# A two-layer graph network on one core: the node norm of a unit as centring and product instead of a shift and eight column operations

## The chip, the core and the metric

The kernel runs on one core of a Trainium2 chip. The metric is the device time of one execution in microseconds; the median of several executions counts. The engines are TensorE (PE, matrix products, with its weight loads as PEld), VectorE (DVE), ScalarE (ACT), GpSimd (POOL, which here issues all gathers and scatters) and SyncE (SP, which issues plain transfers). They run their own instruction streams and meet in semaphores.

## What is computed

Node features x (100,000 x 64, float32) and 25,000 edges (src, dst), sorted by dst. A pre-norm attention layer over the edges comes first, then a pre-norm layer pair of SAGE type:

```python
edge_index = jnp.stack([src, dst])
h = jnp.maximum(_layernorm(x, axis=-1), 0.0)
x = x + _L0_gnn_ref(h, Wq, Wk, Wv, edge_index)          # attention, summed by segment
h = jnp.maximum(_layernorm(x, axis=-1), 0.0)
x = x + _L1_gnn_ref(h, edge_index, edge_attr, W1l, b1, W1r, W2l, b2, W2r)

def _layernorm(x, axis=-1, eps=1e-05):
    m = jnp.mean(x, axis=axis, keepdims=True)
    v = jnp.var(x, axis=axis, keepdims=True)
    return (x - m) / jnp.sqrt(v + eps)

def _sage_conv(x, src, dst, Wl, b, Wr, n_nodes):
    agg = mean of x[src] by dst (0 where a node has no edge)
    return agg @ Wl + b + x @ Wr
# _L1_gnn_ref: h = relu(_sage_conv(x, ..., W1l, b1, W1r)); out = _sage_conv(h, ..., W2l, b2, W2r)
```

The change touches the second layer norm, of all nodes, whose relu is taken later.

## The kernel before

The program has three phases. The first (to about 890 us) makes the attention sums of the edges, 49 rounds of 4 tiles of 128 edges. The second (to about 1520 us) adds them to x, stores the result x1 in DRAM, and scatters the aggregates of the first SAGE layer. The third, the node phase, is the one that the change touches.

The node phase works on 98 units of 1,024 nodes: 128 partitions x 8 rows (R8) x 64 columns, 512 elements per partition. Per unit s:

- SP loads x1 into xa (12 buffers) and the aggregates into the first half of cat (4 buffers, NB).
- DVE, node_statistics(s): eight bn_stats (L673), the negated double mean (L677), and the sum of squares (L681 to L688), which raises ssq_ready.
- ACT, node_rsqrt: Ln and Exp give rstd.
- DVE, node_norm(s): the shift (L818) and eight tensor_scalar with two column scalars (L823) write the normed rows into the second half of cat, and raise cat_ready.
- PE transposes cat in two groups (L1100), ACT copies them with a relu (L996), PE multiplies by W1 (L1118), ACT adds the bias with a relu (L990), PE multiplies by W2 (L1131). Its transposes, W1 and W2 are three stages that run a group apart.
- DVE, output(s): adds x1 to the product in PSUM (L830) and raises y_read.

The DVE loop is written out by hand: in step s come node_statistics(s + 2), output(s - 1), the message of an edge round, its comparison, and node_norm(s + 2). The 49 edge rounds are spread over the steps from s = 21 on (EDGE_AT): DVE makes their scaled messages in three bf16 parts (L845, L847, L848) and the comparison matrices (L837), PE sums (L1152), and DVE totals (L854) into a ring of eight buffers.

POOL has one stream for the phase: 108 gathers of aggregates (27 batches ahead, L482); a wait for the stores of the first 24 units, which are written directly; 49 rounds of four scatters with accumulation into out (L493), each of which waits for its sums and for the landing of the round before, with two more gathers behind each of the first 44; then 37 adds of kept units into out (L580). SP loads aggregates no more than seven rounds ahead of POOL (round_begun).

A DVE instruction that needs the result of the one before waits on vector_step; link issues an instruction and waits for it, mark only counts it.

Of the kernel before, what the change touches and what calls it, by code (L numbers as in the profile page):

```python
# [6 lines left out]
N, E, D, HEADS, HID = 100000, 25000, 64, 4, 128  # L7
HD = D // HEADS
P = 128
# [17 lines left out]
NB = 4  # L27
# [21 lines left out]
R8 = 8  # L49
# [5 lines left out]
NX = 12  # L55
# [12 lines left out]
def gnn_kernel(nc, x, src, dst, Wq, Wk, Wv, W1l, b1, W1r, W2l, b2, W2r, out):  # L68
    fp32, bf16, i32 = mybir.dt.float32, mybir.dt.bfloat16, mybir.dt.int32
    ALU, ACT, AX = mybir.AluOpType, mybir.ActivationFunctionType, mybir.AxisListType  # L70
    V, A, T = nc.vector, nc.scalar, nc.tensor

    ctx = ExitStack()
    with ctx:  # L74
        def sb(name, shape, dt=fp32):
            return ctx.enter_context(nc.sbuf_tensor(name, shape, dt))
# [4 lines left out]
        def sem(name):  # L81
            return ctx.enter_context(nc.semaphore(name))

        def two(make, name, *shape):
            return [make(f"{name}{n}", *shape) for n in range(2)]
# [111 lines left out]
        mean2 = sb("mean2", [P, ROWS])  # L197
# [2 lines left out]
        ssq2 = sb("ssq2", [P, ROWS])  # L200
        logv = sb("logv", [P, ROWS])
        rstd = sb("rstd", [P, ROWS])
        shift = sb("shift", [P, R8])
        both_r = two(sb, "both_r", [P, TILES])
        half_r = two(sb, "half_r", [P, TILES])
        weight = sb("weight", [P, TILES, HEADS])
# [25 lines left out]
        xa = [area[:, n * HALF:(n + 1) * HALF].rearrange("p (r d) -> p r d", d=D) for n in range(NX)]  # L232
        cat = [area[:, (NX + 2 * n) * HALF:(NX + 2 * n + 2) * HALF].rearrange("p (r e d) -> p r e d", e=2, d=D) for n in range(NB)]
# [18 lines left out]
        v_step, a_step = sem("vector_step"), sem("scalar_step")  # L252
# [25 lines left out]
        cat_ready, y_read, msg_ready = sem("cat_ready"), sem("y_read"), sem("messages_ready")  # L278
        catT_done, catT_copied, g_done, g_ready, w2_done = sem("catT_done"), sem("catT_copied"), sem("g_done"), sem("g_ready"), sem("w2_done")
# [18 lines left out]
        def bcast(col, inner):  # L298
            return col.unsqueeze(len(col.shape)).broadcast_to([*col.shape, inner])
# [11 lines left out]
        def node_group(s, q):  # L311
            return 2 * s + len([a for a in EDGE_AT if a < s]) + q
# [286 lines left out]
        def _(dve):  # L599
            steps = 0  # L600

            def mark(ins):
                nonlocal steps
                ins.then_inc(v_step, 1)
                steps += 1
                return steps

            def link(ins):
                dve.wait_ge(v_step, mark(ins))
# [35 lines left out]
            for n in (1, 2):  # L645
                link(V.scalar_tensor_tensor(out=b2sel[:], in0=b2part[:, n, :], scalar=ident[0:3, n:n + 1], in1=b2sel[:],
                                            op0=ALU.mult, op1=ALU.add))
# [14 lines left out]
            def target(b):  # L662
                dve.wait_ge(same_done, b + 1)
                if SAGE > b >= NB:
                    dve.wait_ge(scattered, 64 * (b - NB + 1))
                key = keys_f[:, b, :]
                link(V.scalar_tensor_tensor(out=pushed[:], in0=count[:], scalar=1.0, in1=key[:, TILES:], op0=ALU.is_gt, op1=ALU.mult))
                to = sum_row[b % NB][:] if b < SAGE else dst_row[:, b - SAGE, :]
                V.tensor_tensor(to, pushed[:], key[:, 0:TILES], ALU.add).then_inc(row_ready, 1)

            def deviations(of, n, negative=False):
                for r in range(n):
                    ins = V.bn_stats(stats[:, r, :], of[:, r, :])  # L673
                link(ins)
                even, odd = stats[:, 0:n, 0:3], stats[:, 0:n, 3:6]
                if negative:
                    V.scalar_tensor_tensor(out=mean2[:, 0:n], in0=even[:, :, 1], scalar=-1.0, in1=odd[:, :, 1],  # L677
                                           op0=ALU.mult, op1=ALU.subtract).then_inc(mean_ready, 1)
                else:
                    V.tensor_tensor(mean2[:, 0:n], even[:, :, 1], odd[:, :, 1], ALU.add)  # L680
                landed = mark(V.tensor_tensor(diff[:, 0:n], even[:, :, 1], odd[:, :, 1], ALU.subtract))  # L681
                V.tensor_tensor(ssq2[:, 0:n], even[:, :, 2], odd[:, :, 2], ALU.add)
                dve.wait_ge(v_step, landed)
                link(V.scalar_tensor_tensor(out=diff[:, 0:n], in0=diff[:, 0:n], scalar=float(D // 4), in1=diff[:, 0:n], op0=ALU.mult, op1=ALU.mult))

            def statistics(of, n, negative=False):
                deviations(of, n, negative)
                V.tensor_tensor(ssq[:, 0:n], ssq2[:, 0:n], diff[:, 0:n], ALU.add).then_inc(ssq_ready, 1)  # L688

            def centre(of, to, n):  # L690
                return V.scalar_tensor_tensor(out=to, in0=bcast(mean2[:, 0:n], D), scalar=-0.5, in1=of, op0=ALU.mult, op1=ALU.add)
# [89 lines left out]
            for i in range(ROUNDS):  # L781
# [26 lines left out]
                compare(b)  # L808
                target(b)

            def node_statistics(s):
                dve.wait_ge(x1_in[s % NX], 16 * (s // NX + 1))
                dve.wait_ge(rstd_ready, OUT + s)
                statistics(xa[s % NX], R8, True)

            def node_norm(s):
                dve.wait_ge(rstd_ready, OUT + s + 1)
                link(V.scalar_tensor_tensor(out=shift[:], in0=mean2[:, 0:R8], scalar=0.5, in1=rstd[:, 0:R8],  # L818
                                       op0=ALU.mult, op1=ALU.mult))
                if s >= NB:  # L820
                    dve.wait_ge(catT_done, node_group(s - NB, 1) + 1)
                for r in range(R8):
                    ins = V.tensor_scalar(cat[s % NB][:, r, 1, :], xa[s % NX][:, r, :], rstd[:, r:r + 1], shift[:, r:r + 1], ALU.mult, ALU.add)  # L823
                ins.then_inc(cat_ready, 1)

            def output(s):
                dve.wait_ge(w2_done, node_group(s, 1) + 1)
# [32 lines left out]
            for s in range(2):  # L860
                node_statistics(s)
                node_norm(s)
            for s in range(ALL):
                e = edge_behind(s - 2)
                if e is not None:
                    total(e)
                if s + 2 < ALL:
                    node_statistics(s + 2)
                if s:
                    output(s - 1)  # L870
                e = edge_behind(s - 1)
                if e is not None:
                    message(e)
                e = edge_behind(s)
                if e is not None:
                    equal(e)
                if s + 2 < ALL:
                    node_norm(s + 2)
# [325 lines left out]
```

## Time and profile before

| | us |
|---|---|
| runs | 2278.16, 2279.05, 2280.99 |
| median | 2279.05 |
| profiled execution | 2282.81 |
| its span | 2281.1 |

| engine | busy us | share | instructions |
|---|---|---|---|
| PE | 1371.1 | 60% | 7723 |
| DVE | 1444.0 | 63% | 6315 |
| ACT | 790.7 | 35% | 2160 |
| POOL | 1764.9 | 77% | 1425 |

The span runs from the first to the last instruction. Busy shares are means over three phases with different limits, so they are to be read per stretch. Issue time between instructions doesn't count as busy. PEclk is the granted clock of TensorE as a share of 2.4 GHz.

### The profile page before, as it was taken

What the parts mean: (1) busy time and instruction counts of PE and PEld (TensorE: products, weight loads), DVE (VectorE), ACT (ScalarE), POOL (GpSimd) and SP (SyncE); (2) the same over time, 40 slices, a digit from 0 to 9 for tenths busy, and PEclk for the clock granted to TensorE, in tenths of its full rate; (3) what the DMA queues carried; (4) which work ended last, traced back from release to release, by engine and by line L of the source; (5) the groups of instructions that cost most, each with busy time, mean ns of one, the idle gap of its engine ahead of it and who ended that gap; (6) DMA issues with size and microseconds to landing.
All of it is one profiled execution on the core that took longest, in us unless ns stands there. A gap on an engine that the chain in (4) does not pass through costs nothing. (4 is left out here: it accounts for less than half of the span.)

```text
span 2281.1 us, 29073 instructions
## 1 busy us (share of the span) xinstructions
PE 1371.1 (60%) x7723; PEld 1053.3 (46%) x7723; DVE 1444.0 (63%) x6315; ACT 790.7 (35%) x2160; POOL 1764.9 (77%) x1425
## 2 busy tenths in 40 slices
PE   2466666666667672533333333329999999997730
PEld 1344444444445442533333333326677777776520
DVE  4366555556655554865655656638899999998520
ACT  2556552222222221322222222215555555554420
POOL 7778777777777776888888888867778778787673
PEclk9878777888888875555555555559999999999875
DMA  8944344444444454856566666446665566565489
GB/s 318 347 99 110 88 102 96 102 99 102 111 101 102 99 145 114 242 161 177 156 175 160 176 162 169 109 90 182 176 146 116 120 121 117 118 120 112 72 160 187
DMA packets 307939, 322.63 MB, mean 141 GB/s; under 512 B 210786, under 2 KB 215144, under 8 KB 307778
## 3 DMA queue, kind: packets, MB, share of 16 engines
q1 hardware_dynamic: 177986, 229.54, 30.3%
q0 software_dynamic: 115088, 65.25, 23.9%
q10 hardware_dynamic: 14704, 26.00, 3.6%
q8 instruction: 63, 1.03, 0.2%
q14 instruction: 98, 0.80, 0.1%
HBM read 175.74 MB, written 144.91 MB: 141 GB/s over the span
## 5 line engine op out<-in xcount | busy, mean ns | idle before, releaser
L1021 PE MATMUL bank<-parts,same 128*128 128x64 f32 x980 | 220.5, 422 | 395.8 <-DVE same L657 395.8
L482 POOL DMA_INDIRECT places<-in_x,places x352 | 342.4, 973 | 108.6 <-issue 98.4
L1021 PEld LDWEIGHTS bank<-parts,same 128*128 128x128 f32 x980 | 212.7, 331 | 403.6 <-ACT parts L977 403.6
L493 POOL DMA_INDIRECT agg_sums<-sums,dst_row x196 | 315.6, 1610 | 68.5 <-issue 58.9
L493 POOL DMA_INDIRECT att_sums<-sums,sum_row x196 | 309.9, 1581 | 69.1 <-issue 58.2
L1118 PE MATMUL bank<-catT,w 128*128 128x512 f32 x490 | 263.1, 619 | 10.0 <-ACT catT L996 9.2
L1131 PEld LDWEIGHTS bank<-w2r,gT 128*128 128x128 f32 x1568 | 206.0, 193 | 90.5 <-issue 76.6
L482 POOL DMA_INDIRECT big<-agg_sums,src_key x196 | 191.7, 978 | 62.0 <-issue 56.7
L482 POOL DMA_INDIRECT places<-att_sums,src_key x196 | 191.1, 975 | 61.9 <-issue 52.7
L673 DVE BATCH_NORM_STATS2 stats<-places 128x6 f32<-128x64 f32 x548 | 78.0, 211 | 248.1 <-DMA places<-in_x,places 248.1
L1063 PE MATMUL bank<-big 128*128 128x391 bf16 x392 | 150.4, 384 | 123.7 <-DVE big L745 120.3
L1131 PE MATMUL bank<-w2r,gT 128*128 128x64 f32 x1568 | 200.5, 271 | 0.0
L657 DVE SCALAR_TENSOR_TENSOR same<-key_row,keys_f,bank 128x128 f32<-128x128 f32 (+3 forms) x392 | 190.8, 541 | 13.5 <-DMA key_row<-key_dram 13.2
L996 ACT ACTIVATE catT<-bank 128x512 f32<-128x512 f32 x245 | 144.7, 591 | 151.8 <-PE bank L1100 151.7
L493 POOL DMA_INDIRECT out<-sums,dst_row x100 | 160.4, 1604 | 42.1 <-issue 38.1
L823 DVE TENSOR_SCALAR area<-area,rstd,shift 128x64 f32<-128x64 f32 x784 | 187.1, 342 | 3.6
L493 POOL DMA_INDIRECT out<-same,dst_row x96 | 153.6, 1600 | 42.8 <-issue 40.7
L1021 PE MATMUL bank<-places,same 128*128 128x68 f32 x980 | 144.2, 313 | 63.4 <-DVE places L713 63.4
L990 ACT ACTIVATE gT<-bank,b1c 128x512 f32<-128x512 f32 x245 | 167.7, 685 | 39.2 <-PE bank L1118 33.9
L1021 PEld LDWEIGHTS bank<-places,same 128*128 128x128 f32 x980 | 137.0, 225 | 72.6 <-DVE places L713 72.3
L1049 PE MATMUL bank<-big 128*128 128x392 bf16 x392 | 102.9, 441 | 103.7 <-ACT big L939 80.3
L785 DVE TENSOR_SCALAR z_inv<-places 128x16 f32<-128x16 f32 x49 | 11.6, 236 | 229.2 <-DMA places<-att_sums,src_key 229.2
(142 smaller groups left out, 2890.4 us busy)
## 6 DMA issues: line engine op xcount, KB each, us to landing
att_sums<-places SPq DMA_DIRECT2D x49, 552.5 KB
area<-att_sums SPq DMA_DIRECT2D x49, 544.0 KB, 4.6
agg_sums<-places SPq DMA_DIRECT2D x49, 520.0 KB, 3.0
key_row<-key_dram ACTq DMA_DIRECT2D x98, 256.0 KB
x_dram<-area SPq DMA_DIRECT2D x49, 512.0 KB, 2.7
area<-x_dram SPq DMA_DIRECT2D x98, 256.0 KB, 4.2
area<-agg_sums SPq DMA_DIRECT2D x98, 256.0 KB, 3.5
area<-in_x SPq DMA_DIRECT2D x48, 512.0 KB, 3.4
```

What stands on the lines that cost most here:

```text
L482: pool.indirect_dma_start(out=to, out_offset=None, in_=table, in_offset=bass.IndirectOffsetOnAxis(ap=row, axis=0)).then_inc(s, 16)
L493: pool.indirect_dma_start(out=table, out_offset=bass.IndirectOffsetOnAxis(ap=row_of(j), axis=0), in_=values[:, j, :], in_offset=None, comp ...
L657: ins = V.scalar_tensor_tensor(out=same[b % 2][:, pieces(j):pieces(j + 1)], in0=key_row[b % 2][:, 0:w], scalar=keys_f[:, b, j:j + 1], in1= ...
L673: ins = V.bn_stats(stats[:, r, :], of[:, r, :])
L823: ins = V.tensor_scalar(cat[s % NB][:, r, 1, :], xa[s % NX][:, r, :], rstd[:, r:r + 1], shift[:, r:r + 1], ALU.mult, ALU.add)
L990: A.activation(gT[g % 2][:], G[g % 2], ACT.Relu, bias=b1c[:, 0:1]).then_inc(g_ready, 1)
L996: A.activation(catT[g % 2][:], CATT[:, g % 2, :], ACT.Relu).then_inc(catT_copied, 1)
L1021: ins = T.matmul(to[:, i * width:(i + 1) * width], same[b % 2][:, pieces(j) + i * P:pieces(j) + (i + 1) * P], values[:, j, :], start=(j == ...
L1049: ins = T.matmul(HIST[:, h, 0:HI + 1], low[i % 2][:, t, h * P:(h + 1) * P], high[i % 2][:, t, :], start=(c == 0), stop=(c == COLS - 1))
L1063: T.matmul(HIST[:, c % 2, 0:HI], one, hist_hi[:, h, :], start=(h == 0), stop=False)
L1118: T.matmul(G[g % 2], w1[:], catT[g % 2][:], start=True, stop=True).then_inc(g_done, 1)
L1131: ins = T.matmul(to[:, o:o + D], gT[g % 2][:, t * P:(t + 1) * P], w2r[:], start=not direct, stop=not direct or (q == 1 and t == 3))
```

## The change

Behind the statistics of a unit (now without the negation, so mean2 holds the double mean) DVE writes x - mean2 / 2 into cat, in one scalar_tensor_tensor of 8 x 64 elements by the helper centre, which the edge rounds use too. Ahead of it stands the wait for the transposes of the unit four before, whose buffer it writes. node_norm then multiplies the tile in place by rstd, broadcast along the columns, in one tensor_tensor. The shift tensor goes.

```diff
+            def node_h(s):
+                return cat[s % NB][:, :, 1, :]
+
+            centred = {}
+
             def node_statistics(s):
                 dve.wait_ge(x1_in[s % NX], 16 * (s // NX + 1))
                 dve.wait_ge(rstd_ready, OUT + s)
-                statistics(xa[s % NX], R8, True)
+                statistics(xa[s % NX], R8)
+                if s >= NB:
+                    dve.wait_ge(catT_done, node_group(s - NB, 1) + 1)
+                centred[s] = mark(centre(xa[s % NX], node_h(s), R8))

             def node_norm(s):
                 dve.wait_ge(rstd_ready, OUT + s + 1)
-                link(V.scalar_tensor_tensor(out=shift[:], in0=mean2[:, 0:R8], scalar=0.5, in1=rstd[:, 0:R8],
-                                       op0=ALU.mult, op1=ALU.mult))
-                if s >= NB:
-                    dve.wait_ge(catT_done, node_group(s - NB, 1) + 1)
-                for r in range(R8):
-                    ins = V.tensor_scalar(cat[s % NB][:, r, 1, :], xa[s % NX][:, r, :], rstd[:, r:r + 1], shift[:, r:r + 1], ALU.mult, ALU.add)
-                ins.then_inc(cat_ready, 1)
+                dve.wait_ge(v_step, centred[s])
+                V.tensor_tensor(node_h(s), node_h(s), bcast(rstd[:, 0:R8], D), ALU.mult).then_inc(cat_ready, 1)
```

In the kernel of the change all lines stand one lower up to the norm (L673 becomes L672), and those behind it three higher (L830 becomes L833). The streams of the other four engines are the same instruction for instruction; only that of DVE differs.

DVE in a step without an edge round, before: statistics of unit s + 2 (L673 to L688), residual add of unit s - 1 (L830), shift and columns of unit s + 2.

```order
L673 BN_STATS stats<-area 128x6 x8
L677 SCALAR_TENSOR_TENSOR mean<-stats 128x8
L681 TENSOR_TENSOR diff<-stats 128x8
L682 TENSOR_TENSOR ssq<-stats 128x8
L684 SCALAR_TENSOR_TENSOR diff<-diff 128x8
L688 TENSOR_TENSOR ssq<-ssq,diff 128x8
L830 TENSOR_TENSOR area<-area,bank 128x512
L818 SCALAR_TENSOR_TENSOR shift<-mean,rstd 128x8
L823 TENSOR_SCALAR area<-area,rstd,shift 128x64 x8
```

The same step in the changed kernel:

```order
L672 BN_STATS stats<-area 128x6 x8
L679 TENSOR_TENSOR mean<-stats 128x8
L680 TENSOR_TENSOR diff<-stats 128x8
L681 TENSOR_TENSOR ssq<-stats 128x8
L683 SCALAR_TENSOR_TENSOR diff<-diff 128x8
L687 TENSOR_TENSOR ssq<-ssq,diff 128x8
L690 SCALAR_TENSOR_TENSOR area<-mean,area 128x8x64
L833 TENSOR_TENSOR area<-area,bank 128x512
L827 TENSOR_TENSOR area<-area,rstd 128x8x64
```

The centring (L690) stands between the sum of squares and the residual add, the product (L827) where shift and columns stood.

DVE in a step with an edge round, before, from the sum of squares on: residual add, message (L845 to L848), comparison (L837), norm, and the total of a round (L854).

```order
L688 TENSOR_TENSOR ssq<-ssq,diff 128x8
L830 TENSOR_TENSOR area<-area,bank 128x512
L845 TENSOR_TENSOR parts<-bank,cnt_inv 128x256
L847 TENSOR_TENSOR parts<-parts 128x256
L848 TENSOR_TENSOR parts<-parts 128x256
L837 TENSOR_SCALAR same<-key_row,keys_f 128x128
L837 TENSOR_SCALAR same<-key_row,keys_f 128x256
L837 TENSOR_SCALAR same<-key_row,keys_f 128x384
L837 TENSOR_SCALAR same<-key_row,keys_f 128x512
L818 SCALAR_TENSOR_TENSOR shift<-mean,rstd 128x8
L823 TENSOR_SCALAR area<-area,rstd,shift 128x64 x8
L854 TENSOR_REDUCE sums<-bank 128x256
```

And in the changed kernel:

```order
L687 TENSOR_TENSOR ssq<-ssq,diff 128x8
L690 SCALAR_TENSOR_TENSOR area<-mean,area 128x8x64
L833 TENSOR_TENSOR area<-area,bank 128x512
L848 TENSOR_TENSOR parts<-bank,cnt_inv 128x256
L850 TENSOR_TENSOR parts<-parts 128x256
L851 TENSOR_TENSOR parts<-parts 128x256
L840 TENSOR_SCALAR same<-key_row,keys_f 128x128
L840 TENSOR_SCALAR same<-key_row,keys_f 128x256
L840 TENSOR_SCALAR same<-key_row,keys_f 128x384
L840 TENSOR_SCALAR same<-key_row,keys_f 128x512
L827 TENSOR_TENSOR area<-area,rstd 128x8x64
L857 TENSOR_REDUCE sums<-bank 128x256
```

The message and the comparison have one operation of 512 elements ahead of them that was not there, and one behind them in place of nine.

## Rows read from the trace of the kernel before

**Rows 1.** Windows: busy us (count) per engine, PEclk, DMA share, GB/s

```profile
1524.00:1661.00 137.00, 130.98 (x768) 89.55 (x768) 111.43 (x572) 71.20 (x153) 102.91 (x108) 0.97 0.65 176
1665.00:2130.00 465.00, 417.15 (x2849) 325.48 (x2848) 415.39 (x1790) 230.39 (x462) 373.04 (x266) 0.97 0.59 117
2130.00:2176.00 46.00, 42.48 (x272) 32.07 (x271) 36.61 (x187) 24.59 (x52) 29.75 (x19) 0.97 0.48 78
2179.00:2248.00 69.00, 11.18 (x70) 8.57 (x70) 4.13 (x13) 6.72 (x11) 57.73 (x37) 0.61 1.03 200
```

**Rows 2.** Timeline, 1659 to 1677 us: start, length, engine, line; idle before

```profile
1659.60 0.95 POOL L482 DMA_INDIRECT big<-agg_sums,src_key  x1 [0.30 <-issue]
...
1661.20 0.34 SPq L432 DMA_DIRECT2D out<-area  x1
...
1664.98 1.63 POOL L493 DMA_INDIRECT out<-sums,dst_row  x1 [4.43 <-issue]
...
1675.90 1.76 POOL L493 DMA_INDIRECT out<-sums,dst_row  x1 [0.91 <-issue]
```

**Rows 3.** Timeline, the last rounds and the first add

```profile
2137.43 1.55 POOL L493 DMA_INDIRECT out<-same,dst_row  x1 [2.29 <-issue]
...
2141.53 0.95 DVE L854 TENSOR_REDUCE sums<-bank 128x256 f32<-128x768 f32 x1
...
2167.93 1.55 POOL L493 DMA_INDIRECT out<-sums,dst_row  x1 [2.33 <-issue]
...
2173.52 1.57 POOL L493 DMA_INDIRECT out<-sums,dst_row  x1 [0.30 <-issue]
...
2179.00 1.55 POOL L580 DMA_INDIRECT out<-places,chunk_row  x1 [3.92 <-issue]
```

**Rows 4.** DVE groups by form: count, busy us, mean ns of one

```profile
L823 DVE TENSOR_SCALAR area<-area,rstd,shift 128x64 f32<-128x64 f32 x784 | 187.1, 342 | 3.6
...
L795 DVE TENSOR_TENSOR bank<-area,zn 128x1024 f32<-128x1024 f32 x49 | 59.9, 1222 | 0.0
...
L830 DVE TENSOR_TENSOR big<-area,bank 128x512 f32<-128x512 f32 x48 | 32.7, 681 | 21.2 <-PE bank L1131 21.2
...
L818 DVE SCALAR_TENSOR_TENSOR shift<-mean,rstd 128x8 f32<-128x8 f32 x98 | 15.5, 158 | 30.0 <-ACT rstd L896 30.0
```

**Rows 5.** Timeline, DVE, a norm in the tail

```profile
2145.03 0.69 DVE L830 TENSOR_TENSOR area<-area,bank 128x512 f32<-128x512 f32 x1 [0.84 <-PE bank L1131]
...
2145.64 0.16 DVE L818 SCALAR_TENSOR_TENSOR shift<-mean,rstd 128x8 f32<-128x8 f32 x1
...
2147.62 0.47 DVE L673 BATCH_NORM_STATS2 stats<-area 128x6 f32<-128x64 f32 x3
```

**Rows 6.** Timeline, POOL instructions that start inside a DVE operation

```profile
1046.00 1.22 DVE L795 TENSOR_TENSOR bank<-area,zn 128x1024 f32<-128x1024 f32 x1
1046.33 2.32 POOL L493 DMA_INDIRECT agg_sums<-sums,dst_row  x1 [0.30 <-issue]
...
1597.56 0.69 DVE L830 TENSOR_TENSOR area<-area,bank 128x512 f32<-128x512 f32 x1 [0.78 <-PE bank L1131]
1597.63 0.94 POOL L482 DMA_INDIRECT big<-agg_sums,src_key  x1 [0.30 <-issue]
...
1654.17 0.42 DVE L848 TENSOR_TENSOR parts<-parts 128x256 f32<-128x256 f32 x1
...
1654.27 1.14 POOL L482 DMA_INDIRECT big<-agg_sums,src_key  x1 [0.31 <-issue]
```

**Rows 7.** By source line: min/median/max ns, first and last start us

```profile
L848 DVE TENSOR_TENSOR parts<-parts x49: 424/424/427, 1646.3 to 2139.2; 128x256 f32<-128x256 f32 x49
...
L482 POOL DMA_INDIRECT places<-att_sums,src_key x196: 940/947/1423, 887.9 to 1475.6; - x196
L482 POOL DMA_INDIRECT big<-agg_sums,src_key x196: 939/955/1213, 1524.3 to 2126.6; - x196
```

**Rows 8.** Timeline, PE, after its longest wait

```profile
2129.11 1.12 PE L1100 MATMUL bank<-ident,big 128*128 128x128 f32 x4 [10.01 <-POOLq L557]
```

More of the change, by code:

```diff
@@ L202, in gnn_kernel @@
         rstd = sb("rstd", [P, ROWS])
-        shift = sb("shift", [P, R8])
         both_r = two(sb, "both_r", [P, TILES])
```

## The prediction

> **What bounds the kernel now.** I read the page first (busy shares, the chain that ended last), then the windows of the last phase, then the timeline of GpSimd (POOL) in it. The changed lines run only in the node phase, which starts near 1490 us; everything ahead of it is the same in both kernels. In that phase VectorE (DVE) and TensorE look like the bound: from 1665 to 2130 us DVE is busy 415 and PE 417 of 465 us, POOL only 373 [rows 1]. That reading is wrong, and the timeline of POOL shows why: its instructions follow each other with 0.30 us between them whatever they are [rows 2], a fixed cost of the queue. 266 instructions at 0.30 us add 80 us to the 373, which fills 453 of the 465 us. From 1524 to 1661 us it is 108 x 0.30 + 103 = 135 of 137 us [rows 1].
>
> So the path to the end is POOL's own: 108 gathers of aggregates to 1660.55; a wait of 4.43 us; 49 rounds of four scatters, of which 44 have two gathers behind them; a wait of 3.92 us for the last scatters to land; 37 adds from 2179.00 on, all issued by 2248 [rows 1 to 3]; and the drain of these adds, which keeps the DMA engines at a share of 1.03 from 2179 on [rows 1] and moves as a whole with the first add. The last chain confirms it: it goes back from the adds through DVE and PE steps to the scatters of a round. POOL's waits inside the rounds are short: 0.91 us before the second round [rows 2] and some 2.3 to 3.5 us before each of the last four, which have no gathers to cover the landing of the round before [rows 3]. DVE runs ahead of POOL: it makes the sums of the last round at 2141.53, and POOL scatters them from 2167.93 on [rows 3].
>
> **The change, part by part: DVE's time.** Out go, per unit, the shift (0.158 us) and eight column operations (342 ns each, overlapping) [rows 4]; in the tail of the phase shift and columns take from 2145.64 to the next bn_stats at 2147.62, 1.98 us [rows 5]. In come a centring and a product of 512 elements. Their row doesn't exist before. The nearest are the residual add with one input in PSUM, 512 elements, 0.681 us; the product of 1024 elements, 1.222 us [rows 4]; and a 256-element operation at 0.424 us [rows 7]. Two thirds of the way down from 1024 to 256 gives 0.69, so I take 0.68 each, with 0.61 us to the next operation, as between the residual add at 2145.03 and the shift at 2145.64 [rows 5]. DVE saves 1.98 - 1.22 = 0.76 us per unit, 74 us over 98 units. The centring stands behind ssq, so ScalarE's Ln and Exp start no later and run beside it; what queues behind it on DVE (the residual add of unit s-1, the message) is 0.6 us later and gets it back in front of cat_ready, since the product is 1.3 us shorter than what it replaces. The wait for catT_done moves up by those operations but is met: the residual add of unit s-2 has waited for W2 of the same unit, which follows its transposes. The negated mean at 173 ns becomes an add at 168 ns, nothing.
>
> None of the 74 us lies on POOL's queue, with one exception. The 4.43 us wait at 1660.55 is for the stores of the first 24 units, the last issued by SyncE at 1661.20 [rows 2]. DVE and PE reach unit 23 some microseconds sooner (20 units at 0.4 us and more), so that wait falls to the fixed 0.30: **-4.1 us**. The 0.91 us before the second round may fall too: **-0.6 us**. The waits of the last rounds are landings of POOL's own scatters and stay.
>
> **What the new operations cost POOL.** This is the term that decides. A gather that starts in the middle of the subtraction of message parts (256 elements, both inputs in SBUF, 1654.17 to 1654.59) lasts 1.14 us [rows 6] against a median of 0.955 [rows 7]. A scatter that starts 0.33 us into the 1024-element product, both inputs in SBUF, lasts 2.32 us [rows 6] where its like takes 1.56: 0.76 longer. Both are longer by the DVE operation's end less POOL's start less 0.13 us. I counted in the timeline all starts of POOL instructions that fall into a DVE operation with two SBUF inputs (lines 793, 795, 847, 848): 52, longer by 9.66 us together where the formula gives 9.35; the rows show two of them. Starts that fall into operations with a PSUM input (830, 845, 854): 54, longer by 0.11 us together; a gather 0.07 us into a residual add takes 0.94 [rows 6]. Starts that fall into the column operations now removed: 30, longer by 0.08 us together. So the change takes away 98 x 8 operations that never hold POOL, and puts in 196 that do: centring reads the mean and x, the product reads the centred tile and rstd, all in SBUF.
>
> The price of one: it covers POOL's start for 0.68 - 0.13 = 0.55 us, and a start inside waits half of that on average, so the stall is (starts per us) x 0.55 x 0.55 / 2 = rate x 0.151 us. The gather run has 108 / 137 = 0.79 starts per us, the rounds 266 / 465 = 0.57, the last rounds 19 / 46 = 0.41 [rows 1]. I put 27 units in the gather run, 61 in the rounds, 8 in the last ones: 54 x 0.79 x 0.151 = 6.4; 122 x 0.57 x 0.151 = 10.5; 16 x 0.41 x 0.151 = 1.0 us. Of the first, 4.1 us only use up the wait that is gone anyway.
>
> The Trainium skill, page "SBUF — State Buffer", section "Who interferes with whom", has a DVE instruction with two SBUF inputs contend with a GpSimd instruction that reads SBUF, through a read port that the two share, and the holder keeps it for its whole instruction; the trace agrees on who contends, but frees POOL 0.13 us ahead of the end. By the whole 0.68 us the three stalls would be 9.9, 16.1 and 1.5 us, an estimate of +22.8 us in all. The same section lets the other side be blocked for the whole of POOL's instruction too; the trace doesn't show it, since line 848 takes 424 to 427 ns in all 49 places [rows 7].
>
> **Sum.** 6.4 - 4.1 + 10.5 + 1.0 - 0.6 = +13.2 us on POOL's path. The profiled execution has 2282.81 us, of which 2281.1 are span; it would be 2296.0. The median of the runs shown is 3.76 us below it, 2279.05, and the forecast stands against that: **2292.2 us**.
>
> **Bounds.** The starts of DVE and POOL need not be independent. For lines 847 and 848 chance gives 98 x 0.57 x 0.29 x 0.29 / 2 = 2.35 us and the trace has 3.95, a factor of 1.7. For 793 and 795, where DVE follows POOL's landings in step, chance gives about 19 us (49 rounds, eight starts in each from 888 us on [rows 7], 0.62 per us) and the trace 5.7, a factor of 0.3. With 0.3 the sum is 1.9 - 4.1 + 3.5 - 0.6 = +0.7 (2279.8 us); with 1.7 it is 10.9 - 4.1 + 19.6 - 0.6 = +25.8 (2304.9 us). The new operations run freely against POOL, as 847 and 848 do, so I take the middle.
>
> **Rivals.**
> First, no stall, or one that the beat of the two engines avoids. For it: line 691, the same centring on 256 elements, met no start of POOL in its first part, so a scalar_tensor_tensor with two SBUF inputs is untested; against it: line 793 with a broadcast input holds POOL. Then only -4.1 - 0.6 = -4.7 is left: 2274.3 us, on the other side. It decides below a quarter of the chance stall (17.9 us x 0.26 = 4.7).
> Second, the centring doesn't hold POOL and the product does: half the stall, 3.2 - 4.1 = -0.9 and +5.8 - 0.6, +4.3: 2283.4 us.
> Third, DVE is the bound after all and its 74 us arrive, less the part in the tail: from 1524 to 2130 us 88 units x 0.76 = 67, 2212 us. For it speaks only the busy share; against it the 0.30 us between all POOL instructions.
> Fourth, TensorE waits more in lumps for POOL and falls to the granted clock of 0.5 (1.2 GHz), so that sums come late. For it: after a wait of 10.01 us for POOL the four transposes at 2129.11 take 1.12 us [rows 8], where the profile has them at 0.6 with the clock full. Against: the sums are several rounds ahead, and a slow PE only gives up that lead. If it cost the lead at every second of the last ten rounds, 5 x 2 us on top: 2302 us.
>
> **Chances.** Forecast with both bounds of its phase 0.70, first rival 0.10, second 0.10, third 0.02, fourth 0.08. The range 2280 to 2303 us leaves out the first and third rivals and the upper edge. A measurement of this kernel can tell 0.2% (4.6 us) from no change: faster by more 0.06 (third, half of the first), within it 0.14 (half of the first, the half of the second below 2283.6, the low edge of the phase), slower by more 0.80.
>
> **What would show it.** In the profile after: lines 823 and 818 gone, a group of 98 centrings and one of 98 products at about 0.68 us; DVE busy some 74 us less. POOL's groups with the same counts but longer: the mean of the gathers of aggregates up by about 0.05 us, of the scatters into out by 0.04 us, the busy time of POOL up by 15 to 18 us. The last of the first 108 gathers ends near 1667, the first scatter follows 0.30 us later, the first add starts near 2192. PE and DVE come to wait for POOL earlier than before. The prediction is wrong if POOL's instructions inside the new operations keep 0.94 and 1.56 us, or if POOL shows waits for DVE's sums.

## The result and the profile after

| | before | after |
|---|---|---|
| median of all runs, us | 2278.61 (4 runs) | 2296.95 (4 runs) |
| lowest and highest, us | 2277.92, 2280.99 | 2296.07, 2298.17 |
| span of the profiled execution, us | 2281.1 | 2294.3 |
| DVE busy, us | 1444.0 | 1373.2 |
| POOL busy, us | 1764.9 | 1784.8 |

The change is slower: ratio 1.0073 with a 95% interval of 1.0057 to 1.0089, 18.3 us between the medians. DVE has 70.8 us less to do, POOL 19.9 us more, with the same 1425 instructions.

The two spans differ by only 13.2 us, since the profiled execution of the kernel before took 2282.81 us, 4.2 above its median, and that of the change 2296.07, 0.9 below. The 13.2 are not a confirmation of the forecast's 13.2; the medians are the measure, and the spans serve to split the time.

The windows of the change (busy us and count of PE, PEld, DVE, ACT, POOL; PEclk, DMA share, GB/s), which answer to rows 1:

```profile
1524.00:1662.00 138.00, 134.46 (x817) 94.80 (x818) 99.69 (x427) 78.28 (x162) 104.88 (x108) 0.97 0.71 187
1662.00:2140.00 478.00, 409.56 (x2816) 323.06 (x2815) 367.99 (x1338) 233.29 (x455) 385.31 (x264) 0.95 0.58 111
2140.00:2191.00 51.00, 48.03 (x308) 37.39 (x309) 34.94 (x149) 28.87 (x59) 34.67 (x21) 0.94 0.44 71
```

In the rounds DVE is busy 368 of 478 us now, 77% after 89%, and POOL needs 385.3 us for 264 instructions where it needed 373.0 for 266. The groups of DVE by form that are new (count, busy us, mean ns of one, idle us before them), which answer to rows 4:

```profile
L690 DVE SCALAR_TENSOR_TENSOR area<-mean,area 128x512 f32<-128x512 f32 x98 | 67.1, 685 | 0.0
L827 DVE TENSOR_TENSOR area<-area,rstd 128x512 f32<-128x512 f32 x98 | 66.8, 682 | 31.4 <-ACT rstd L899 31.2
```

The gathers of aggregates and the two kinds of scatters into out, from the page's costliest groups, in the same columns:

```profile
L481 POOL DMA_INDIRECT big<-agg_sums,src_key x196 | 197.6, 1008 | 61.5 <-issue 58.2
...
L492 POOL DMA_INDIRECT out<-same,dst_row x96 | 162.2, 1689 | 43.7 <-issue 40.9
L492 POOL DMA_INDIRECT out<-sums,dst_row x100 | 166.1, 1661 | 38.3 <-issue 35.0
```

The timeline at the last gather of the run of 108, the first scatter and the next round's first, and then at the first add (start, length, engine, line, idle before), which answer to rows 2 and 3:

```profile
1660.85 0.94 POOL L481 DMA_INDIRECT big<-agg_sums,src_key  x1 [0.30 <-DMA big<-agg_sums,src_key]
1662.23 1.63 POOL L492 DMA_INDIRECT out<-sums,dst_row  x1 [0.43 <-issue]
...
1672.94 1.63 POOL L492 DMA_INDIRECT out<-sums,dst_row  x1 [0.30 <-issue]
```

```profile
2188.89 1.68 POOL L492 DMA_INDIRECT out<-sums,dst_row  x1 [0.30 <-issue]
2192.82 1.55 POOL L579 DMA_INDIRECT out<-places,chunk_row  x1 [2.25 <-issue]
```

Centring and product cost 0.685 and 0.682 us. The gathers take 1008 ns on average after 978, the scatters into out 1689 and 1661 after 1600 and 1604. The waits of 4.43 and 0.91 us in rows 2 are 0.43 and 0.30, and that of 3.92 us in rows 3 is 2.25.

From the timelines of both kernels, POOL's path piece by piece, in us of the profiled executions:

| piece | before | after | difference |
|---|---|---|---|
| start of the 108 gathers | 1524.30 | 1523.02 | -1.3 |
| 108 gathers | 136.25 | 138.78 | +2.5 |
| wait for the direct stores | 4.43 | 0.43 | -4.0 |
| 44 rounds with gathers | 462.60 | 477.81 | +15.2 |
| last five rounds | 47.5 | 50.5 | +3.0 |
| wait for the last landing | 3.9 | 2.3 | -1.6 |
| adds and their drain | 102.1 | 101.5 | -0.6 |

The start is ahead of all changed work on this path, and the last two rows are landings and DMA time, which move by such amounts between executions of one kernel (2.4 and 2.3 us of wait in two profiles of the change).

What makes the rounds longer is to be seen where POOL and DVE stand side by side. POOL and the two new DVE operations in the timeline of the last rounds of the change:

```profile
2160.76 0.68 DVE L690 SCALAR_TENSOR_TENSOR area<-mean,area 128x512 f32<-128x512 f32 x1
...
2160.90 1.97 POOL L492 DMA_INDIRECT out<-same,dst_row  x1 [3.75 <-issue]
...
2162.73 0.68 DVE L827 TENSOR_TENSOR area<-area,rstd 128x512 f32<-128x512 f32 x1
...
2163.18 1.68 POOL L492 DMA_INDIRECT out<-same,dst_row  x1 [0.30 <-issue]
...
2165.05 0.69 DVE L690 SCALAR_TENSOR_TENSOR area<-mean,area 128x512 f32<-128x512 f32 x1
...
2165.16 2.00 POOL L492 DMA_INDIRECT out<-same,dst_row  x1 [0.30 <-issue]
...
2167.02 0.68 DVE L827 TENSOR_TENSOR area<-area,rstd 128x512 f32<-128x512 f32 x1
...
2167.47 1.68 POOL L492 DMA_INDIRECT out<-same,dst_row  x1 [0.30 <-issue]
```

A scatter that starts 0.14 us into a centring takes 1.97 us, one 0.45 us into a product 1.68; undisturbed they take 1.63 and 1.57. I summed, for every POOL instruction of the phase, its length less the undisturbed length of its place in its group (gathers 1.015, 0.980, then 0.945 us; scatters 1.627, 1.579, 1.566, 1.560). This sum is called stall below. It was 5.9 us before and is 26.0 now: 3.7 in the 108 gathers (0.7 before), 19.0 in the 44 rounds (4.9), 3.3 in the last five (0.3). Of the 26.0, 12.4 us fall on starts inside the centring, 8.2 on 27 inside the product, 2.5 inside the message subtractions, and 2.4 on 8 starts inside the last and longest comparison (L840, 512 elements). By the prediction's formula (end of the DVE operation less POOL's start less 0.13 us) the 27 starts in the product should cost 8.1 us. In the centring, 35 starts that lie 0.08 to 0.51 us behind its start cost 12.2 us where the formula gives 12.3. Four more fall together with its start, from 0.015 us ahead of it to 0.014 us behind it. They cost nothing, where the formula would give 2.4 us; there the centring is the longer one, 0.71 to 0.74 us:

```profile
1672.94 1.63 POOL L492 DMA_INDIRECT out<-sums,dst_row  x1 [0.30 <-issue]
1672.95 0.71 DVE L690 SCALAR_TENSOR_TENSOR area<-mean,area 128x512 f32<-128x512 f32 x1
```

The comparisons (L837 before, L840 after) read one SBUF tensor and write bf16, and they hold POOL too. In the kernel before, 7 starts inside the 512-element one are longer by 1.0 us together (formula 0.9). One of them, 0.28 us ahead of the end of the four comparisons, takes 1.78 us where 1.58 is undisturbed:

```profile
1833.63 1.27 DVE L837 TENSOR_SCALAR same<-key_row,keys_f 128x128 bf16<-128x128 f32 x4
...
1834.62 1.78 POOL L493 DMA_INDIRECT out<-sums,dst_row  x1 [0.30 <-DMA big<-agg_sums,src_key]
```

Two of the 8 starts in the change are longer by 0.8 us each: they start in the comparison and are held through the product behind it, up to 0.13 us before that one's end. So the new operations cost some 1 us more than the 20.6 us of the starts inside them.

### The profile page after: what moved, and what is told of

The parts are those of the page before. It is cut to its first block and busy times, and to the rows that moved or that the text cites. A ratio compares the mean times of both kernels' runs of the same rounds, so it can differ in the third digit from the quotient of the medians.

```text
span 2294.3 us, 28391 instructions
## 1 busy us (share of the span) xinstructions
PE 1363.5 (59%) x7723; PEld 1050.3 (46%) x7723; DVE 1373.2 (60%) x5629; ACT 799.4 (35%) x2160; POOL 1784.8 (78%) x1425
## 5 line engine op out<-in xcount | busy, mean ns | idle before, releaser
L481 POOL DMA_INDIRECT big<-agg_sums,src_key x196 | 197.6, 1008 | 61.5 <-issue 58.2
L672 DVE BATCH_NORM_STATS2 stats<-places 128x6 f32<-128x64 f32 x548 | 78.1, 211 | 245.8 <-DMA places<-in_x,places 245.8
L1066 PE MATMUL bank<-big 128*128 128x391 bf16 x392 | 153.4, 391 | 119.1 <-DVE big L744 116.2
L492 POOL DMA_INDIRECT out<-same,dst_row x96 | 162.2, 1689 | 43.7 <-issue 40.9
L492 POOL DMA_INDIRECT out<-sums,dst_row x100 | 166.1, 1661 | 38.3 <-issue 35.0
L1067 PE MATMUL bank<-big 128*128 128x391 bf16 x392 | 150.4, 384 | 0.0
```

Source lines behind the costliest of these rows:

```text
L481: pool.indirect_dma_start(out=to, out_offset=None, in_=table, in_offset=bass.IndirectOffsetOnAxis(ap=row, axis=0)).then_inc(s, 16)
L492: pool.indirect_dma_start(out=table, out_offset=bass.IndirectOffsetOnAxis(ap=row_of(j), axis=0), in_=values[:, j, :], in_offset=None, comp ...
L1066: T.matmul(HIST[:, c % 2, 0:HI], one, hist_hi[:, h, :], start=(h == 0), stop=False)
L1067: ins = T.matmul(HIST[:, c % 2, 0:HI], one, hist_lo[:, h, :], start=False, stop=(h == 1))
```

## The experiments

All are compared with the kernel before, run on the same chip beside them; its executions scattered more there (2274 to 2294 us over all these measurements) than in the first measurement, so the ratio with its interval is the measure. Stalls, the wait for the direct stores and the landing waits (below) are from one profile of each.

| kernel | stall | of it in the new operations | wait for stores | landing waits | ratio (95%) |
|---|---|---|---|---|---|
| before | 5.9 | | 4.4 | 11.4 | |
| the change | 26.0 | 20.6 | 0.4 | 12.5 | 1.0073 (1.0057 to 1.0089) |
| e9, the change again | 30.2 | 23.7 | 0.4 | 11.6 | 1.0070 (1.0047 to 1.0093) |
| e1, centring only | 11.9 | 6.9 | 0.4 | 18.2 | 1.0036 (1.0023 to 1.0048) |
| e2, product only | 17.4 | 10.8 | 0.5 | 13.1 | 1.0042 (1.0026 to 1.0058) |
| e3, halves | 18.1 | 8.9 | 0.8 | 9.4 | 1.0034 (1.0021 to 1.0047) |
| e10, quarters | 9.3 | 4.6 | 0.3 | 15.9 | 1.0018 (1.0003 to 1.0032) |
| e4, PSUM operands early | 4.2 | 0.0 | 0.3 | 9.6 | 0.9984 (0.9968 to 0.9999) |
| e11, e4 again | 4.6 | 0.0 | 0.3 | 13.2 | 0.9989 (0.9974 to 1.0003) |
| e7, SBUF operands early | 5.8 | 2.8 | 0.3 | 20.4 | 1.0003 (0.9988 to 1.0017) |
| e8, e4 and message by tile | 3.9 | 0.0 | 0.3 | 17.0 | 0.9999 (0.9985 to 1.0013) |
| e5, extra op, two inputs | 6.5 | 1.6 | 5.1 | 10.0 | 1.0006 (0.9992 to 1.0020) |
| e6, extra op, one input | 6.3 | 0.0 | 5.1 | 8.2 | 0.9994 (0.9980 to 1.0008) |
| e12, small aggregate loads | 4.5 | | 4.9 | 6.8 | 0.9974 (0.9961 to 0.9987) |

**Each half alone.** e1 keeps the centring and takes the product back to columns:

```diff
-                V.tensor_tensor(node_h(s), node_h(s), bcast(rstd[:, 0:R8], D), ALU.mult).then_inc(cat_ready, 1)
+                for r in range(R8):
+                    ins = V.tensor_scalar(cat[s % NB][:, r, 1, :], cat[s % NB][:, r, 1, :], rstd[:, r:r + 1], None, ALU.mult)
+                ins.then_inc(cat_ready, 1)
```

> The changed kernel with its centring kept as one operation of 512 elements (two SBUF inputs), and the product by rstd taken back to eight operations of 64 columns with a column scalar. Theory, POOL is held only by DVE operations with two SBUF inputs: 98 of the 196 holders are left. In the trace of the change POOL's instructions that start inside the centring are longer by 12.4 us together and those inside the product by 8.2, so this kernel keeps about 12 us of stall and the 4 us saved at the wait for the direct stores: before + 8, near 2287 us (2283 to 2291). Rival, the harm lies in the new place of the centring or of the wait in front of it, not in the inputs: as slow as the change, near 2297 us. Rival, the product alone does the harm: near 2275 us.

e2 keeps the product, halved, and centres by columns to twice the deviation:

```diff
-                centred[s] = mark(centre(xa[s % NX], node_h(s), R8))
+                for r in range(R8):
+                    ins = V.tensor_scalar(cat[s % NB][:, r, 1, :], xa[s % NX][:, r, :], 2.0, mean2[:, r:r + 1], ALU.mult, ALU.add)
+                centred[s] = mark(ins)
...
-                V.tensor_tensor(node_h(s), node_h(s), bcast(rstd[:, 0:R8], D), ALU.mult).then_inc(cat_ready, 1)
+                V.scalar_tensor_tensor(out=node_h(s), in0=node_h(s), scalar=0.5, in1=bcast(rstd[:, 0:R8], D),
+                                       op0=ALU.mult, op1=ALU.mult).then_inc(cat_ready, 1)
```

> The other half: centring by eight operations of 64 columns (twice the difference), the product as one operation of 512 elements with two SBUF inputs and a factor 0.5. Theory of the two inputs: about 8 us of stall left, 4 us saved at the wait: before + 4, near 2283 us (2279 to 2288), and in the trace no POOL instruction longer inside the centring columns. Rival, any operation of 512 elements at these places does it, or the place of the centring: near 2297 us.

Both lie between the two kernels, at +0.36 and +0.42%, some 8 and 10 us. The place of the centring is not the cause, for e2 has columns in the same place and its stall inside them is 0.6 us over 760 of them. The split was not as expected: the centring alone has 6.9 us of stall instead of 12, the product alone 10.8 instead of 8. A different rhythm of DVE meets POOL at other points.

**Length.** e3 and e10 cut both operations in two and in four (the centring of e3; the product is cut alike, and e10 takes two rows at a time):

```diff
-                centred[s] = mark(centre(xa[s % NX], node_h(s), R8))
+                for r in (0, R8 // 2):
+                    ins = V.scalar_tensor_tensor(out=node_h(s)[:, r:r + R8 // 2, :], in0=bcast(mean2[:, r:r + R8 // 2], D), scalar=-0.5,
+                                                 in1=xa[s % NX][:, r:r + R8 // 2, :], op0=ALU.mult, op1=ALU.add)
+                centred[s] = mark(ins)
```

> The changed kernel with centring and product each cut into two operations of 256 elements, same elements in all. Theory, an operation of length L holds POOL's start for L - 0.13 us and a start inside waits half of that: per unit 4 x 0.29 x 0.29 / 2 = 0.168 against 2 x 0.55 x 0.55 / 2 = 0.302 times the rate of starts, so the 20.3 us of stall in the change become 11 and the time falls by 9, to about 2288 us (2285 to 2292). Rival, the stall goes with the elements that DVE reads through the port: no change, 2297 us. Rival, DVE time counts: 0.3 us more of it per unit, above 2297 us.

> The changed kernel with centring and product each cut into four operations of 128 elements. By the formula a holder of some 0.29 us covers POOL's start for 0.16 us: 8 x 0.16 x 0.16 / 2 = 0.10 per unit against 0.302, so a third of the 20.3 us of stall is left, some 7 us, and 4 us are saved at the wait: before + 3 us (0 to 6), 5 us below the halves. Rival, the stall goes with the elements: as the change, before + 16.

The same elements in whole, half and quarter operations give 20.6, 8.9 and 4.6 us of stall in them, where 20.3, 11 and 7 were expected. The time follows: +18.3, +7.8 and +4.1 us by the ratios. A rule by elements alone is out. The column misses a part in e3: five starts inside the last comparison, just ahead of the first half of the product, are longer by 0.80 to 0.89 us each, up to the end of the second half less 0.13 us, 4.3 us together. The whole stall less that of the kernel before, 20.1, 12.2 and 3.4 us, counts them, and it fits the 20.3, 11 and 7 as well.

**Inputs, and DVE's time.** e4 keeps the operations of 512 elements in units 0 to 20 and moves mean and rstd into PSUM (ACT writes rstd there); later units have the old norm:

```diff
+        MEAN_P, RSTD_P = bank[:, 4, 480:480 + R8], bank[:, 5, 480:480 + R8]
...
+                centred[s] = mark(V.scalar_tensor_tensor(out=node_h(s), in0=bcast(MEAN_P, D), scalar=-0.5, in1=xa[s % NX],
+                                                         op0=ALU.mult, op1=ALU.add))
...
+                V.tensor_tensor(node_h(s), node_h(s), bcast(RSTD_P, D), ALU.mult).then_inc(cat_ready, 1)
```

> Old norm from unit 21 on. Units 0 to 20 get centring and product of 512 elements, but mean and rstd are written into free columns of two PSUM banks, so that each operation has one SBUF input only. Theory: no POOL instruction is held, DVE is as fast as in the change in this stretch, and the wait of 4.43 us for the direct stores falls to about 0.4: before - 4, near 2274.6 us (2273 to 2276.5). Rival, any 512-element operation holds POOL: 3 us of stall in the gather run, near 2277.6 us. Rival, the wait of 4.43 us is not due to DVE's pace: 2278.6 us.

> The kernel with PSUM operands in units 0 to 20 again, since the bare wait for the direct stores is worth 4 us and the interval of the first measurement reached to 0.01% of no change. Theory: before - 4 us, ratio 0.998, no POOL instruction longer inside the early centrings and products. Rival, the saving at the wait is eaten by landings of the rounds, which wait for POOL's own scatters: ratio 1.000.

The timeline of e4, POOL beside the same two operations, now with an input in PSUM (L829 and L843):

```profile
1545.60 0.68 DVE L829 SCALAR_TENSOR_TENSOR area<-bank,area 128x512 f32<-128x512 f32 x1
...
1545.82 0.95 POOL L485 DMA_INDIRECT big<-agg_sums,src_key  x1 [0.30 <-issue]
...
1548.08 0.68 DVE L843 TENSOR_TENSOR area<-area,bank 128x512 f32<-128x512 f32 x1
...
1548.32 0.95 POOL L485 DMA_INDIRECT big<-agg_sums,src_key  x1 [0.30 <-issue]
```

The first gather starts 0.22 us into the centring, the second 0.24 us into the product; both take 0.95 us, as undisturbed ones do. Two SBUF inputs would make the first 0.33 us longer by the formula.

Sixteen starts of POOL lie inside such operations, more than 0.13 us ahead of their ends. Together they are longer by 0.02 us, where the formula for two SBUF inputs gives 4.9. In e11 16 such starts and in e8 17 are no longer either. This is the plainest test of the cause: the same operation of the same length, and only the home of eight numbers per partition differs. The wait for the stores falls to 0.3 us in both profiles, so DVE's pace sets it. Of the 4.1 us, the first measurement shows 3.6 and the second 2.5, whose interval reaches no change.

e7 is the same with the operands in SBUF, in units 0 to 23:

> The new norm with SBUF operands in units 0 to 23, the old one behind them. Theory: the gather run gets its 3 us of stall (3.0 in the trace of the change) and the wait of 4.43 us falls to 0.4: before - 1 us, 2 to 3 us above the kernel with PSUM operands in the early units; no added stall behind 1665 us. Rival, the loss comes from the early units: above before.

Its 108 gathers have 2.9 us of stall as expected, all 2.8 in the new operations from six starts inside the centring, none inside the product. The ratio, 1.0003 (0.9988 to 1.0017), can't tell the +0.7 us from the -1 us expected, and its interval overlaps that of e4.

e5 and e6 add to the kernel before one superfluous operation in every second unit from 24 on, ahead of the columns, in e5

```diff
+                if s >= DIRECT and s % 2 == 0:
+                    link(V.tensor_tensor(cat[s % NB][:, :, 1, :], xa[s % NX], bcast(rstd[:, 0:R8], D), ALU.mult))
```

and in e6

```diff
+                if s >= DIRECT and s % 2 == 0:
+                    link(V.reduce_sum(extra[:], xa[s % NX], axis=AX.X))
```

> The kernel before, plus one superfluous product of 512 elements (x by rstd, both in SBUF, overwritten by the columns behind it) in every second unit from 24 on: 37 operations, 25 us more of DVE time. Theory of the port: some 37 x 0.57 x 0.55 = 12 starts of POOL fall into them and are longer by the formula, 3.2 us together; before + 3 us, plus whatever the next kernel shows for DVE's time alone. Rival, DVE's time is what counts: before + up to 25 us, and the same as the next kernel.

> The control: in the same places a sum over the columns of x (512 elements, one SBUF input, about 0.68 us, output of 8 elements) instead of the superfluous product. Theory of the port: no start of POOL is longer inside it, and DVE's 25 us are covered by POOL's queue: same as before within 1 us. Rival, DVE's time counts: up to 25 us slower, as the kernel above.

A POOL start inside each of them, first e5, then e6:

```profile
2072.99 0.69 DVE L823 TENSOR_TENSOR area<-area,rstd 128x512 f32<-128x512 f32 x1
...
2073.30 1.87 POOL L493 DMA_INDIRECT out<-same,dst_row  x1 [0.30 <-issue]
```

```profile
2116.57 0.69 DVE L824 TENSOR_REDUCE extra<-area 128x8 f32<-128x512 f32 x1
2116.86 1.55 POOL L494 DMA_INDIRECT out<-sums,dst_row  x1 [0.30 <-issue]
```

The scatter in e5 takes 1.87 us, that in e6 1.55. Nine starts in e5 are longer by 1.58 us together (formula 1.57), eight in e6 by nothing. That is half of the 3.2 us expected for e5, which the timing can't tell from no change; the 25 us more on DVE cost nothing that the intervals show in either (at most 4.6 us in e5 and 1.8 in e6). The one input of e6 is not a rule for all operations, since the comparisons hold POOL with one.

**The message.** e8 adds to e4 the two message subtractions cut by tile:

```diff
-                link(V.tensor_tensor(parts[:, 1], parts[:, 0], upper[:, 0], ALU.subtract))
-                V.tensor_tensor(parts[:, 2], parts[:, 1], upper[:, 1], ALU.subtract).then_inc(msg_ready, 1)
+                for n in range(2):
+                    for t in range(TILES):
+                        one = slice(t * D, (t + 1) * D)
+                        ins = V.tensor_tensor(parts[:, n + 1, one], parts[:, n, one], upper[:, n, one], ALU.subtract)
+                    if n == 0:
+                        link(ins)
+                ins.then_inc(msg_ready, 1)
```

> As the kernel with PSUM operands in units 0 to 20, and the two subtractions of the message (256 elements, two SBUF inputs) cut into four operations of 64 elements each. By the formula an operation of 0.2 us holds POOL for 0.07 us: the 2.4 to 4 us of stall at the message go: before - 7 us, about 3 us below the kernel with the early units alone. Rival, the message takes some 0.8 us more of DVE per edge round and PE waits for it, so POOL's sums come late: no gain over that kernel, or a loss.

The forecast of -7 us fell: 0.9999 (0.9985 to 1.0013). The stall at the message went from 2.4 to 1.1 us only, and it was not DVE's lateness that ate the rest, since the sums of every round are made at least 13.9 us before POOL scatters them. The landing waits were 17.0 us instead of 9.6.

**Landing waits.** Before each of the 43 rounds that follow on two gathers POOL may still wait for the landing of the round before. What exceeds the fixed 0.30 us there is the landing wait of the table. It is 6.8 to 20.4 us over the kernels. Stall and stores alone would put e1, e7, e8 and e10 some 5 to 6 us lower than they came out. With the landing wait the sum of the three columns, less the same sum of the kernel before, comes within 1.5 us of the ratio in ten of thirteen:

| kernel | change | e1 | e2 | e3 | e5 | e6 | e8 | e10 | e11 | e12 | e4 | e7 | e9 |
|---|---|---|---|---|---|---|---|---|---|---|---|---|---|
| three columns, us | +17.2 | +8.8 | +9.3 | +6.6 | -0.1 | -2.1 | -0.5 | +3.8 | -3.6 | -5.5 | -7.6 | +4.8 | +20.5 |
| by the ratio, us | +16.6 | +8.2 | +9.6 | +7.8 | +1.4 | -1.4 | -0.2 | +4.1 | -2.5 | -5.9 | -3.6 | +0.7 | +16.0 |

e4, e7 and e9 are off by 4 to 4.5 us; the columns are of one profile, the ratio of several runs, and the landing wait moves between profiles of one kernel. A wait is mostly long where SP issued two or more loads from 3 us before to 1.5 us behind the end of the fourth scatter: in e7 25 rounds with at most one such load waited 0.12 us on average, 18 with two or more 0.98. That goes with the loads, but doesn't show that they are the cause. e12 takes bytes away: the aggregate loads of units from 24 on move one row per partition instead of eight, and the other rows of these tiles hold old data.

```diff
-                sp.dma_start(cat[s % NB][:, :, 0, :], unit_of(agg_sums, s).rearrange("p (r d) -> p r d", d=D)).then_inc(agg_in[s % NB], 16)
+                rows = R8 if s < DIRECT else 1
+                sp.dma_start(cat[s % NB][:, 0:rows, 0, :], unit_of(agg_sums, s).rearrange("p (r d) -> p r d", d=D)[:, 0:rows, :]).then_inc(agg_in[s % NB], 16)
```

> The kernel before, with SyncE's loads of aggregates for units from 24 on cut from eight rows per partition to one (32 KB instead of 256 KB; the other seven rows keep old data, so the result of these units is not the reference's). Nothing changes on DVE, PE or in POOL's instructions. In the traces so far POOL's waits for the landing of its round, beyond the fixed 0.30 us, sum to 8 to 20 us over the 43 rounds that have gathers in between; a wait is some 0.1 us where at most one load of SyncE was issued within 3 us before and 1.5 us behind the end of the fourth scatter, and 0.4 to 1.3 where two or more were. Theory, the loads hold up the landing by their bytes: the 11.4 us of the kernel before fall to 6 or less, before - 5 us. Rival, the number of loads or something else sets it: unchanged, before + 0.

The landing waits are 6.8 us instead of 11.4 (6 or less was expected), and the time 5.9 us less by the ratio (0.9974, 0.9961 to 0.9987). So the bytes of these loads cost time, and 4.6 us of it appear as waits for landings, in one profile of each. Which unit pace brings loads and scatters together is not shown: two profiles of one kernel differ by 1 us (the change) and 3.6 us (e4), the kernels by up to 13.6.

**e9** repeats the change beside the others:

> The change itself again, beside the kernel before on this chip. The trace of the change shows 26.0 us by which POOL's instructions are longer than their undisturbed lengths, against 5.9 in the kernel before, and 4.0 us less at the wait for the direct stores: 16 us. Theory: before + 16 us, within 4, and again about 20 us of stall inside centring and product. Rival, part of the 18 us between the medians is something else that the one profile did not catch: the stall stays, the difference doesn't fit it.

1.0070 (1.0047 to 1.0093), 16 us, with 30.2 us of stall: the two profiles of the change differ by 4 us in it.

## Why the prediction held, and where its terms did not

The forecast was +13.2 us with a range of 2280 to 2303 us; measured are 2296.95 us, +18.3. The mechanism held. The total came out nearer than its terms: 3.4 us too much in the gathers and 3.6 us too little in the rounds cancel, and that is luck. Point by point:

- **POOL's queue is the path.** Held. 71 us less of DVE brought nothing beyond the wait for the stores, and e6's 25 us more of DVE cost nothing that its interval shows.
- **0.68 us each, DVE 74 us less.** 0.685 and 0.682 us; 70.8 us less.
- **-4.1 us at the direct stores.** Held, 4.0 less.
- **-0.6 us before the second round.** Held there, 0.91 to 0.30 us. But over all rounds the landing waits rose from 11.4 to 12.5 us, a term the prediction had at nothing; e12 shows that they hang on loads beside the scatters too, not on POOL's scatters alone.
- **6.4 us in the 108 gathers.** 3.0 more than before. The units come every 4.80 us there, and the product met few starts (0.8 us of stall against 2.7 for the centring). The mis-sized step is the assumption of chance: from 1543 to 1620 us every fourth unit (19.2 us apart) has its centring met 0.09 to 0.14 us behind its start and its product at 0.57 us, where POOL is no longer held; the three units between are met at neither.
- **10.5 us in the rounds.** 14.1 more than before (18.4 in e9). The formula for one hit held for the product, 8.2 us of 8.1, and for the centring, 12.2 of 12.3, but for the four starts that fall together with the centring's own. So what was mis-sized is how many starts are met and how early in the operation, which the prediction left to chance, with a factor of up to 1.7 for the edge; the hits in all three stretches cost 20.6 us where it had 17.9.
- **1.0 us in the last rounds.** 3.1. There the units come every 4.29 us on DVE (2160.76 and 2165.05 above), and two disturbed scatters take 1.97 + 0.30 + 1.68 + 0.30 = 4.25 us. All twelve scatters from 2160.90 on are hit. I read this as a lock through the stall itself, each one putting POOL's next start into the next DVE operation; no run took that step apart.
- **The rivals.** That the centring doesn't hold POOL fell: the starts inside it cost 12.4 us, and e1 with the centring alone is 8 us slower than the kernel before. That DVE is the bound fell. That the beat avoids the stalls fell for the whole, but came up for the product in the gather run. Longer waits of PE for POOL did appear, 12.3 us at most after 10.01, as the view of waits of the change has it (us in total, times, longest):

```profile
PE bank L1103 <- POOLq L556: 42.4, 5, 12.3
```

  TensorE's granted clock fell with them, to 0.85 from 2000 to 2100 us where it had been 0.97. But the sums were still made at least 19 us ahead of their scatters, so neither cost anything, and the fourth rival fell too.
- **What the profile was to show.** POOL is busy 19.9 us more where 15 to 18 was said, the gathers are longer by 0.03 instead of 0.05 us, the scatters into out by 0.09 and 0.06 instead of 0.04. The last of the 108 gathers was said to end near 1667 and ends at 1661.8, since the run started 1.3 us sooner and grew by 2.5 us, not 6.4; the first add starts at 2192.82, near the 2192 named.

The trace agrees with the rule of the Trainium skill, page "SBUF — State Buffer", section "Who interferes with whom", on which DVE operations contend with POOL, here those with two SBUF inputs; on the length of the hold they differ: held to the recorded end, the 27 hits of the product would cost 8.1 + 27 x 0.13 = 11.6 us, and they cost 8.2. The columns, which by that section may contend in a 2-port mode, were not seen to hold POOL: in the kernel before, 70 starts inside them and more than 0.13 us ahead of their ends are longer by 0.13 us together (the prediction counted 30 starts). The comparisons, single-input operations as well, do hold it, by the 1.0 us named above.

## What to carry to other kernels

Before a row of small operations on DVE is fused into one large one, look at what else reads SBUF through the gathers' engine: if POOL's queue is the path, an operation with two SBUF inputs can hold up that queue, the same work in halves and quarters less (20.6, 8.9 and 4.6 us here), and with one input in PSUM not at all. An operation with one SBUF input is not safe by that alone: the 512-element comparison holds POOL, the 512-element sum of e6 and the 64-element columns don't, and no run shows what makes the difference. A busy share of 90% does not make an engine the bound; a queue whose instructions always stand the same 0.30 us apart does, at a busy share of 80%.

Of the kernels that leave nothing out the fastest, with PSUM operands in the first 21 units and the old norm behind them, is worth 0.1 to 0.16%, at the edge of what can be measured.

## What the runs showed that I had not expected

POOL and DVE can fall into step, with three times the stall of chance (3.1 instead of 1.0 us in the last rounds), or keep out of each other's way (0.8 us for the product in the gather run). When both start within some 0.015 us of each other, DVE's centring is longer by 0.02 to 0.05 us and POOL is not held at all. And the wait for a scatter's landing is longer where two or more loads of another queue are issued around its last part: 0.45 to 0.98 us on average over the kernels with full loads, after 0.01 to 0.14. Over the rounds such waits are 7 to 20 us, as large as the effect of the change.
